# Combining, projections and head sums joined into one stage of half-tile steps

## The edit

One stage, `combine_and_project`, takes the place of the gathering stage, of the queries and gates, and of the first half of the attention. It is a table of 44 steps: in step h GpSimd issues three gathers, half a tile, and every engine takes the work that a function of the step gives it. The keys and values of a context tile, their head sums and their mask run in steps 8 to 33; queries and gates of a chunk run some steps after its last tile is mixed. The masked sums are written to memory and `attend` reads them back. The low part of the context moves from GpSimd to VectorE, and so does the norm's fourth tile, to ScalarE; the copy of the queries is gone. The feature map's lower side goes through ScalarE alone. Inputs and results are the same.

```diff
--- before.py
+++ after.py
-def transposed_norm(nc, c, name, beside, mixing):
...
-def combine_parts(nc, ctx, c, plan, y_dram):
...
+        else:
+            t, name = ((w.up_b, "up"), (w.down_b, "down"))[n - 20]
+            sp.dma_start(t[:, :], i[f"L1_ffn_w_{name}_lora_b"]).then_inc(w.loaded, 16)
-def prepare_weights(nc, ctx, c, i, w):
...
-def queries_and_gates(nc, c):
...
+def timetable(steps, stages):
+    for step in range(steps):
+        for n, at, f in stages:
+            for k in range(n):
+                if at(k) == step:
+                    f(k)
+def combine_and_project(nc, c, i, w, plan, y_dram, sums_dram):
...
+        turn = lambda p: c.ps[:, p % 2, :].rearrange("p (n k w) -> p n k w", n=2, k=KT)
+        bank = lambda n: c.ps[:, 4 + n % 4, :]
+        kv = lambda u: c.ps[:, 2 + u % 2, :]
+        total = c.ps[:, 4:6, 0:2 * (P + 1)].rearrange("p k (e n) -> p k e n", e=2)
+        q_bank, g_bank = c.ps[:, 6, :], c.ps[:, 7, :]
+        BANKS, HT = 13, HID // P
+        HALF = TOP // 2
+        STEPS = 2 * NT + 12
+        fill_at = lambda n: n // 2
+        kv_at = lambda u: 8 + 3 * u // 2
+        later = lambda at, by: lambda k: at(k) + by
+        stats_at = lambda ch: 8 * ch + 7
+        pair_at = lambda p: 8 * (p // 2) + 9 + p % 2
+        out_at = lambda n: 8 * (n // 2) + 12 + 2 * (n % 2)
+        block = ctx.enter_context(nc.Block())
+        @block.gpsimd
+        def _(pool):
+            def gather(half):
+                t = half // 2
+                for k in range(HALF * (half % 2), HALF * (half % 2 + 1)):
+                    if t >= 2:
+                        pool.wait_ge(mixed, TOP * (t - 2) + k + 1)
+                    pool.indirect_dma_start(out=yk[:, t % 2, k, :], out_offset=None, in_=y_dram,
+                                            in_offset=bass.IndirectOffsetOnAxis(ap=plan.slot[:, t, k:k + 1], axis=0)
+                                            ).then_inc(fetched[half % 4], 16)
...
+            timetable(STEPS, [(2 * NT, lambda h: h, gather), (1, lambda _: 1, set_rows)])
...
+            def keep(u):
+                sp.wait_ge(sums_ready, u + 1)
+                sp.dma_start(sums_dram[u], sums[:, u % 2, :, :, :].rearrange("p k e n -> p (k e n)")).then_inc(kept[u % 2], 16)
...
+            def mix(half):
+                t = half // 2
+                dve.wait_ge(fetched[half % 4], 16 * HALF * (half // 4 + 1))
+                for k in range(HALF * (half % 2), HALF * (half % 2 + 1)):
+                    if k:
+                        dve.wait_ge(mixed, TOP * t + k)
+                    nc.vector.scalar_tensor_tensor(out=c.X[:, t, :], in0=yk[:, t % 2, k, :], scalar=plan.weight[:, k, t:t + 1],
+                                                   in1=c.X[:, t, :], op0=ALU.mult, op1=ALU.add).then_inc(mixed, 1)
...
+            def context_low(u):
+                dve.wait_ge(ch_ready, u + 1)
+                nc.vector.tensor_tensor(clo[:, u % 2, :, :], c.CT[:, u, :, :], chi[:, u % 2, :, :].bitcast(F32),
+                                        ALU.subtract).then_inc(cl_ready, 1)
+            def key(u):
+                dve.wait_ge(exp_ready, u + 1)
+                if u >= 2:
+                    dve.wait_ge(summed, u - 1)
+                nc.vector.scalar_tensor_tensor(out=keys[:, u % 2, :], in0=kv(u)[:, 0:D], scalar=0.0, in1=exp_k[:, u % 2, :],
+                                               op0=ALU.max, op1=ALU.add).then_inc(keys_ready, 1)
+            def mask_sums(u):
+                dve.wait_ge(summed, u + 1)
+                if u >= 2:
+                    dve.wait_ge(kept[u % 2], 16 * (u // 2))
+                nc.vector.tensor_tensor(sums[:, u % 2, :, :, 0:P], total[:, :, :, 0:P],
+                                        c.ones16[:, None, None, :].to_broadcast([P, KT, 2, P]), ALU.mult)
+                heads = c.ones16[:, :].rearrange("p (h d) -> p h d", d=HEAD1)[:, None, None, :, 0]
+                nc.vector.tensor_tensor(sums[:, u % 2, :, :, P:], total[:, :, :, P:P + 1].to_broadcast([P, KT, 2, HEADS_HALF]),
+                                        heads.to_broadcast([P, KT, 2, HEADS_HALF]), ALU.mult).then_inc(sums_ready, 1)
+            def feature(n):
+                dve.wait_ge(q_exp_ready, n + 1)
+                nc.vector.scalar_tensor_tensor(out=c.QF[:, n % 2, 512 * (n // 2):512 * (n // 2) + 512], in0=q_bank, scalar=0.0,
+                                               in1=exp_q[:, n % 2, :], op0=ALU.max, op1=ALU.add).then_inc(q_done, 1)
+            def gate(n):
+                dve.wait_ge(tanh_ready, n + 1)
+                nc.vector.tensor_scalar(c.GATE[:, n % 2, 512 * (n // 2):512 * (n // 2) + 512], tanh_g[:, n % 2, :], 0.5, 0.5,
+                                        ALU.mult, ALU.add).then_inc(gate_done, 1)
+            timetable(STEPS, [(BANKS, fill_at, weight_low), (NT, later(kv_at, 2), mask_sums), (NT // 2, later(pair_at, 1), norm_low),
+                              (NT, later(kv_at, -1), context_low), (2 * NT, lambda h: h, mix), (CH, later(stats_at, 1), offset), (CH, stats_at, stats),
+                              (NT, later(kv_at, 1), key), (2 * CH, out_at, feature), (2 * CH, out_at, gate)])
+        @block.tensor
...
+            def keys_values(u):
+                pe.wait_ge(cl_ready, u + 1)
+                if u == 0:
+                    pe.wait_ge(wl_ready, BANKS)
+                if u >= 2:
+                    pe.wait_ge(vals_ready, u - 1)
+                    pe.wait_ge(keys_ready, u - 1)
+                for k in range(KT):
+                    mm = product(nc, kv(u), (chi[:, u % 2, k, :], clo[:, u % 2, k, :]), (c.WH[:, 3 + k, :], c.WL[:, 3 + k, :]),
+                                 k == 0, k == KT - 1)
+                mm.then_inc(kv_ready, 1)
+            def total_heads(u):
+                pe.wait_ge(keys_ready, u + 1)
+                pe.wait_ge(vals_ready, u + 1)
+                if u >= 1:
+                    pe.wait_ge(sums_ready, u)
+                for k in range(KT):
+                    mm = nc.tensor.matmul(total[:, k, :, :], keys[:, u % 2, k * P:(k + 1) * P], vals[:, u % 2, k, :, :],
+                                          start=True, stop=True)
+                mm.then_inc(summed, 1)
+            def project(n):
+                cols = slice(512 * (n // 2), 512 * (n // 2) + 512)
+                pe.wait_ge(low_ready, 2 * (n // 2) + 2)
+                for m, out, before, ready in ((0, q_bank, q_done, q_ready), (1, g_bank, tanh_ready, g_ready)):
+                    if n:
+                        pe.wait_ge(before, n)
+                    for k in range(KT):
+                        of = slice(k * D + (n % 2) * P, k * D + (n % 2 + 1) * P)
+                        mm = product(nc, out, (c.WH[:, m, of], c.WL[:, m, of]), (c.XH[:, k, cols], c.XL[:, k, cols]),
+                                     k == 0, k == KT - 1)
+                    mm.then_inc(ready, 1)
+            timetable(STEPS, [(BANKS, fill_at, fill), (NT, later(kv_at, 2), total_heads), (2 * CH, out_at, project),
+                              (NT, kv_at, keys_values), (NT // 2, pair_at, turn_norm)])
+        @block.scalar
...
+            def rstd(ch):
+                act.wait_ge(stats_ready, 4 * ch + 4)
+                nc.scalar.preload_act_table_set(EXP_SET)
+                nc.scalar.activation(c.rstd[:, four(ch)], c.stats[:, four(ch), 1], ACT.Ln, bias=c.eps[:, 0:1]).then_inc(log_ready, 1)
+                act.wait_ge(log_ready, ch + 1)
+                nc.scalar.activation(c.rstd[:, four(ch)], c.rstd[:, four(ch)], ACT.Exp, scale=-0.5).then_inc(rstd_ready, 1)
+                nc.scalar.preload_act_table(ACT.Exp)
...
+            def key_value(u):
+                act.wait_ge(kv_ready, u + 1)
+                if u >= 2:
+                    act.wait_ge(summed, u - 1)
+                if u == 0:
+                    act.wait_ge(rows_set, 4)
+                nc.scalar.activation(minus[:, u % 2, :], kv(u)[:, 0:D], ACT.Relu, scale=-1.0)
+                for e in range(2):
+                    last = nc.scalar.mul(vals[:, u % 2, :, e, 0:P], halves(kv(u)[:, D:2 * D]), rows[:, e:e + 1])
+                last.then_inc(vals_ready, 1)
+                act.wait_ge(vals_ready, u + 1)
+                nc.scalar.activation(exp_k[:, u % 2, :], minus[:, u % 2, :], ACT.Exp, scale=-1.0).then_inc(exp_ready, 1)
+            def curves(n):
+                act.wait_ge(q_ready, n + 1)
+                if n >= 2:
+                    act.wait_ge(q_exp_ready, n - 1)
+                nc.scalar.activation(below[:, n % 2, :], q_bank, ACT.Relu, scale=-1.0)
+                act.wait_ge(g_ready, n + 1)
+                if n >= 2:
+                    act.wait_ge(gate_done, n - 1)
+                nc.scalar.activation(tanh_g[:, n % 2, :], g_bank, ACT.Tanh, bias=c.half_bg[:, n % 2:n % 2 + 1],
+                                     scale=0.5).then_inc(tanh_ready, 1)
+                act.wait_ge(tanh_ready, n + 1)
+                if n >= 2:
+                    act.wait_ge(q_done, n - 1)
```

(157 more changed lines are left out.)

406 lines of the change are left out of this document (134 added, 272 removed).

## The program it belongs to

```python
x = x + tanh(g_xattn[0]) * softmax_attention(layernorm(x), ctx, ctx)
x = x + tanh(g_ffn[0]) * experts(layernorm(x))      # 6 of 32 experts for each token, and a shared one
x = x + tanh(g_xattn[1]) * linear_attention(layernorm(x), ctx)
x = x + tanh(g_ffn[1]) * quantized_mlp(layernorm(x))

# linear_attention: 16 heads of width 16, sequences of 64
q = feature(query @ Wq.T);  gate = sigmoid(query @ Wg.T + bg)
k, v = split(ctx @ Wkv.T);  k = feature(k)           # feature(z) = z + 1 if z > 0 else exp(z)
out = ((q @ (k.T @ v)) / (q . sum(k) + 1e-6) * gate) @ Wo.T
```

## Where the time went without the edit

| what | value |
|---|---|
| time, median of 3 (lowest to highest) | 886.87 us (886.0 to 887.4) |
| the profiled execution | 885.42 us, its span 883.3 us |
| busy: PE, DVE, ACT, POOL | 667.7, 540.0, 384.8, 354.6 us |
| granted TensorE clock, mean of the span | 0.864 |
| 520 to 660 us: PE busy, granted clock | 36 us of 140, 0.50 to 0.60 |
| DVE work of one tile in the attention: keys, masked sums, quotient, gate, low part, addition | 0.43, 0.68 + 0.19, 0.17 + 0.25 + 0.43, 0.42, 0.49, 0.48 us |
| GpSimd: low part of the context, copy of the queries, norm of one tile | 0.74, 0.41, 1.23 us |
| ACT: one table load | 1.28 us |

### One profiled run, no edit

How to read it: one execution, slowest core, us unless ns; L and a number is a source line. 1 busy time by engine, 2 the same in 40 slices (tenths; PEclk the granted TensorE clock), 3 DMA queues, 4 the chain that set the end, 5 groups by cost and what they waited for, 6 DMA issues and landing times. The chain is left out here.

```text
span 883.3 us, 15412 instructions
## 1 busy us (share of the span) xinstructions
PE 667.7 (76%) x4249; PEld 472.2 (53%) x4250; DVE 540.0 (61%) x1365; ACT 384.8 (44%) x735; POOL 354.6 (40%) x456
## 2 busy tenths in 40 slices
PE   2799999966777599999999940240549799689997
PEld 1344444424555478888887730120327588467775
DVE  4778999866788755555555443454444377764443
ACT  2699999956245134433443330110123455353231
POOL 4734333005343556666665357777720232010000
PEclk9799999996799689999999975555558999889999
DMA  5323322203970137786667833333310000000001
GB/s 190 92 65 109 97 82 73 61 2 124 246 184 0 42 120 209 208 250 173 169 172 153 138 99 101 101 96 95 95 30 1 0 1 0 1 1 24 21 2 47
DMA packets 85421, 81.13 MB, mean 92 GB/s; under 512 B 30272, under 2 KB 75152, under 8 KB 85376
## 3 DMA queue, kind: packets, MB, share of 16 engines
q1 hardware_dynamic: 73744, 49.21, 18.7%
q0 software_dynamic: 11344, 31.34, 14.9%
q10 hardware_dynamic: 288, 0.00, 0.0%
HBM read 55.48 MB, written 25.03 MB: 91 GB/s over the span
## 5 line engine op out<-in xcount | busy, mean ns | idle before, releaser
L1088 POOL DMA_INDIRECT xg<-xn_dram,token_of x127 | 122.2, 962 | 84.5 <-PE ps L1136 76.9
L390 ACT ACTIVATE probs<-ps 128x1024 f32<-128x1024 f32 x128 | 129.1, 1021 | 9.1 <-PE ps L338 2.3
L1145 PE MATMUL ps<-gate_up_w,xt 128*128 x508 | 108.9, 339 | 11.0 <-issue 7.4
L1230 POOL DMA_INDIRECT yk<-y_dram,slot x96 | 96.8, 1009 | 46.3 <-issue 28.1
L1145 PEld LDWEIGHTS ps<-gate_up_w,xt 128*128 128x128 f32 x508 | 83.6, 198 | 24.8 <-issue 14.6
L1187 DVE COPY xt<-ps 128x256 f32<-128x256 f32 x127 | 53.9, 424 | 68.7 <-PE ps L1136 68.6
L554 PE MATMUL ps<-ident,xattn_xn 128*128 128x128 f32 x32 | 8.7, 428 | 104.0 <-ACT xattn_xn L573 104.0
L352 PE MATMUL ps<-probs,vals 128*32 128x256 f32 x1024 | 81.4, 391 | 0.1
L1239 DVE SCALAR_TENSOR_TENSOR X<-yk,weight_of,X 128x256 f32<-128x256 f32 x96 | 46.6, 485 | 56.6 <-DMA yk<-y_dram,slot 53.8
L338 PE MATMUL ps<-q,k_head 128*128 128x256 f16 x512 | 78.2, 276 | 1.6 <-ACT probs L390 1.6
L1160 PE MATMUL ps<-down_w,ht 96*128 x254 | 77.5, 388 | 0.2 <-ACT y L1177 0.2
(11 more groups left out here) (259 smaller groups left out, 1576.4 us busy)
## 6 DMA issues: line engine op xcount, KB each, us to landing
y_dram<-y SPq DMA_DIRECT2D x127, 128.0 KB
split_dram<-split SPq DMA_DIRECT2D x16, 256.0 KB, 2.1
k<-split_dram SPq DMA_DIRECT2D x64, 64.0 KB, 1.9
q<-split_dram SPq DMA_DIRECT2D x64, 64.0 KB, 2.0
gate_up_w<-L_ffn_wg SPq DMA_DIRECT2D x16, 192.0 KB, 4.5
gate_up_w<-L_ffn_wu SPq DMA_DIRECT2D x16, 192.0 KB, 5.1
down_w<-L_ffn_wd SPq DMA_DIRECT2D x8, 384.0 KB, 5.5
X<-x SPq DMA_DIRECT2D x4, 512.0 KB, 8.3
```

Of the source, the lines that this page charges most:

```text
L390: nc.scalar.activation(probs[:, w, :, :, :], scores(w % 2), ACT.Exp, scale=ALPHA).then_inc(exped, 1)
L1088: pool.indirect_dma_start(out=xg[:, b % RING, :], out_offset=None, in_=xn_dram, in_offset=bass.IndirectOffsetOnAxis(ap=plan.token[:, b:b + ...
L1145: mm = nc.tensor.matmul(gate_up(r), xt[:, r % RING, k, :], w.gate_up[:, bass.ds(e, 1), k, :].rearrange("p a f -> p (a f)"), start=(k == 0) ...
L1230: pool.indirect_dma_start(out=yk[:, t % 2, k, :], out_offset=None, in_=y_dram, in_offset=bass.IndirectOffsetOnAxis(ap=plan.slot[:, t, k:k ...
```

## Measured

Faster: a run takes 3.1% less time than it did.

| | before | after |
|---|---|---|
| median | 887.13 us (886.0 to 888.32, 4 runs) | 859.28 us (856.47 to 864.73, 4 runs) |
| ratio to before | | 0.9693, 95% interval 0.9644 to 0.9743 |
| the profiled execution, its span | 885.42, 883.3 us | 864.73, 863.0 us |

The kernel is 28 us faster. The profiled execution of after is the longest of its four, 5.4 us over the median. Its first gather starts at 520.9 us, that of before at 515.2 us. The work up to there computes the same in all kernels of this study, and their first gathers start anywhere from 513.2 to 520.9 us.

A forecast was written before the change was run, and what follows sets the result against it. The gathers were taken to bound the joined stage. Saving 25 us ahead of the attention and 22 us in it made 840 us; 3 us for VectorE's waits gave 843 us, between 828 and 862 us.

The forecast's parts named there:

- 3 us for waits: In the gathering stretch: waits of VectorE that hold up gathers add 3 us to the kernel's 840 us.
- the gathers should go on setting this stage: Joined stage: gathers, not TensorE, set its length, with the last gather near 642 us.
- TensorE's load: Under the gathers: projections, key and value sums and other TensorE work take 90 to 150 us in a 125 us stretch.
- its way to be slower: Joined stage: in-order VectorE, waiting for projections, blocks mixing at half clock; stage 75 us longer, kernel 915 us; slower 0.03.
- The clock's term: Under the gathers: a fuller TensorE is mostly granted full clock, 0.22 us per 512-column matmul instead of 0.43 us.
- Behind the last gather: Between last gather and attention: a serial tail of 31 us, ending at 673 us instead of 698 us.
- Attention: The attention over 16 tiles takes 50 us with filling instead of 72 us, 22 us saved.
- the 2.8 us a tile: In the attention: each tile takes about 2.8 us instead of 4.5 us.
- the chain from gating over ScalarE and back: In the attention: this chain is counted in the time of a tile, about 2.8 us.
- The loads of the sums: In the attention: sums passing through memory, 0.28 MB a tile, fetched four tiles ahead, should stay hidden.
- 25 us saved ahead of the attention: Before the attention: projections and key and value sums under the gathers let it start at 673 us instead of 698 us.
- The feed forward: After the attention: the feed forward takes the remaining 113 us and nothing in it changes.

## Afterwards

### Why the prediction was right in direction and in range, and where it missed

The prediction was 843 us, between 828 and 862 us; measured were 859.3 us, 28 us less than before instead of 44 us. That the time lies inside the range is in part luck: the gathers and the work behind them took 22 us more than the 161 us forecast (127 and 31 us, and 3 us for waits), and the attention 8.5 us less than its 50 us. With the attention at its 50 us the kernel would have taken about 868 us, by this estimate.

**The main cause of the measured gain** is that the keys, values and head sums of the context lie under the gathers, where TensorE had worked 33 of 129 us. The stretch from the first gather to the attention, which took them in, grew by 5.8 us (177.4 to 183.2 us), and the attention, which no longer holds them, went from 73.5 to 41.5 us. With them put behind the gathers again, and nothing else changed, the kernel takes 895.3 us, 36.0 us more than the 859.3 us of the change and slower than before (ratio 1.0105, 1.0084 to 1.0127). That run shows the cause but overstates its size: 36.0 us are more than the whole gain, because behind the gathers this work stood alone at 3.8 us a tile, while the attention without it is only 2.0 us a tile shorter.

**The step that failed: "the gathers should go on setting this stage".** They were to take 127 us from first to last start, with 3 us more for waits of VectorE that hold them up. They took 145.9 us (128.9 us before). The reasoning compared TensorE's load with the length of the stretch and looked at no order. TensorE's load was sized rightly, 104 us where 90 to 150 us were forecast. But VectorE takes its steps in order, and in 11 of them it first stood idle for TensorE's head sums, 22.7 us in all; TensorE in turn had waited for the keys that VectorE makes at the end of the step before. One such turn took 5.16 us, where the three gathers of a step take 3.75 us. The mixing that frees the gathers' buffers stood behind that wait, and GpSimd waited 26.4 us for it, about 20 us more than the 0.30 us that pass between any two gathers. With the masking of the head sums moved behind the mixing the kernel took 853.1 us (gathers 139.5 us), with the feature map and gate of the queries moved behind it as well 846.5 us (gathers 131.9 us). Moving only these last took 861.8 us, no gain: the waits cover for one another. With the context's work taken out of these steps the gathers took 126.2 us, about the forecast length. The prediction did name such a blocking as its way to be slower, but with the projections as what VectorE waits for, and at 75 us; what came was mainly the wait for the head sums, and it made the gathers 17 us longer than before.

**The clock's term was only partly right.** TensorE, 71% busy in the gathers, was expected "mostly" at full clock; it had 0.69 in the mean, up from 0.53. At half clock a turn is about 1 us longer (2.1 against 1.1 us for the head sums of a tile). The Trainium skill (TensorE: Matmul & The Clock Gate, What's actually happening) has the gate throttled by default and released by activity; the trace agrees, as the clock during the gathers rose from 0.53 to 0.69 as TensorE's work in them rose from 33 to 104 us. No run changed the clock alone, so its share of the longer gathers stays open.

**Behind the last gather** 31 us were predicted and 37.3 us measured. The two closing projections, put at 5 us of matmuls each and their curves, came 6.7 us apart. What was missing is that VectorE is behind by then: its last mixing starts 13.1 us after the last gather's start, where it starts 4.2 us after it with the context's work moved behind the gathers.

**Attention** was put at 50 us and took 41.5 us. The term that was sized wrongly is the 2.8 us a tile: the last additions of fifteen tiles span 27.2 us, 1.8 us a tile. VectorE's work was sized rightly (30.4 us busy, 1.9 us a tile, against 2.0), but the wait added for the chain from gating over ScalarE and back does not show: other tiles' work covers it. The loads of the sums were hidden as forecast, all but the first, which is issued only when the stage begins (start, length in us; the first line is the loads from memory, the second TensorE's first work):

```profile
704.07 8.19 SPq L1598 DMA_DIRECT2D sums_in<-sums_dram  x7
...
708.91 2.99 PE L1609 MATMUL ps<-sums_in,QF 128*64 128x136 f32 x24 [7.58 <-DMA sums_in<-sums_dram]
```

4.8 us of the 41.5 us are this wait. The start of the old attention was also read 6 us late, at 698 instead of 692 us.

**Queries and gates** were counted as part of 25 us saved ahead of the attention. The stretch from first gather to attention got 5.8 us longer, so nothing was saved there. With the projections behind the gathers the kernel took 886.6 us, but by an estimate 28.5 us of that are their serial form on single banks (6.8 us from one to the next, 2.8 us before). What a stage of their own on four banks would give was not run.

**The low part of the context** moved to VectorE is neither cost nor gain: with it back on GpSimd the kernel took 860.2 us, with gathers of 157.7 us and VectorE no longer behind at their end (4.5 us instead of 13.1 us). The feed forward was unchanged, as predicted (117.2 and 117.4 us).

### What to carry to other kernels

When independent work is laid under a stream of transfers, compare not only the engines' loads with its length but the longest turn between engines within one step with the time that the step's transfers take. Put what frees the buffers first in each engine's step, and a result that another engine computes in the same step last or a step later. Change such orders together: one wait taken away may only show the next.

### What was not expected of the hardware

- The four head-sum matmuls of a tile took 1.0 to 2.1 us within one stage, as the granted clock there, in means of 10 us, changed between 0.50 and 1.00 while TensorE was busy 71% of the time.
- In all eight kernels traced the first of the 96 gathers takes GpSimd 2.45 to 2.46 us and the second 1.89 to 1.90 us, all later ones 0.94 to 1.2 us, with 0.30 us between two where nothing is waited for.
- Executions of the kernel after spread over 8 us (856.5 to 864.7 us), those of before over 2.3 us. What sets that was not looked into.
